# Building the one-hot of edge targets on GpSimd, in fourteen compares of 128x128, instead of on VectorE in one of 128x1792

## The chip, the cores and the metric

The kernel runs on one core of one Trainium2 chip. The metric is the device time of one execution in microseconds, lower is better. The engines are named as the profile names them: PE (TensorE, matrix products; PEld its weight loads), DVE (VectorE), ACT (ScalarE), POOL (GpSimd) and SP (SyncE, which here issues transfers). Each engine runs its own instruction list in order and waits for others by semaphores.

## The reference, cut to what matters

A graph of 6250 nodes and 200000 edges, sorted by target, goes through four layers of graph networks. The change lies in a stage that prepares lists of edges for all of them and also sums, per target node, the edge weights (the degrees of the first layer) and the number of edges:

```
deg = jax.ops.segment_sum(w_f, dst_f, num_segments=N)            # first layer
deg_inv_sqrt = jnp.where(deg > 0, jax.lax.rsqrt(deg), 0.0)
...
degree = jax.ops.segment_sum(jnp.ones((num_edges,), node_state.dtype), dst, num_segments=num_nodes)   # fourth layer
```

## The kernel before, in words

**Items.** The edges are cut into 112 groups of 1792: 128 partitions x `GC` = 14 edges, so that a chunk is 14 columns wide and each column holds one edge per partition. An item is a group and a window of 128 target nodes; a table `items_d` has for each item the window's first node, its group and a place in the lists. Here there are 112 items. The slot-list stage (its tiles are named `prep_...`) runs over them in a loop of 28 turns with `SL` = 4 items each; the buffers marked `par` are double, one for even and one for odd items.

**What each engine does for item k.**

- SP loads the item's four numbers into `itm` once DVE has added up the item two before it.
- POOL (lines 574 to 602) reads the group's number into a register, waits until item k - 2 is done with the double buffers, and posts the item: it copies the targets and keys of the group (`dg`, `kg`), subtracts the item's base (`off`, `kk`, `at`), copies the fields (`fld`, `w2`, `wm`) and raises `posted`: eight instructions, none wider than 84 elements.
- DVE (line 735 on) makes from them `OJ`, the one-hot of an edge's key over 98 places (L672), a comparison of the keys of one partition with each other (`twin`, L674 to L677), then for the item before the ranks (`cnt`, `pfx`, `prod`, `rank`, L691 to L698) and the one-hot of the ranks `OHr` (L699), adds up for the item two before what PE has summed (L712, L715), multiplies `OJ` with three parts of the weight (`OJF`, L724), and last makes `OHd` (L731), the one-hot of the edge's target in the window of 128: [128 partitions, 14 columns, 128].
- ACT multiplies `OJ` with two more fields (L616), 28 instructions per item.
- PE does `ranks` of item k (L805 to L810), `place` of item k - 1 (L820) and `degrees` of item k (L829): 14 products of `wm`, four columns wide (three parts of the weight, and ones), with `OHd`.

**What sets the order.** Everything is written out by hand; within an item DVE's instructions mostly wait for its own one before (`own.step`). DVE's first instruction of an item, `win` (L667), waits for `posted`; POOL's posting of item k waits, among others, for `product`, which PE's `degrees` raises, of item k - 2. `at`, the target minus the window's base, is kept twice side by side in bf16 so that DVE can compare two columns at a time with `iob`, the numbers 0 to 127 in bf16. `hotd` tells PE that `OHd` is there; `degrees` waits for it.

Of the kernel before, what the change touches and what calls it, by code (L numbers as in the profile page):

```python
# [26 lines left out]
BF16 = mybir.dt.bfloat16  # L27
# [3 lines left out]
ALU = mybir.AluOpType  # L31
# [4 lines left out]
P = 128  # L36
# [9 lines left out]
GC = 14  # L46
# [48 lines left out]
def passed(eng, tick):  # L95


    eng.sem_inc(tick, 1)


def over(ap, n):

    return ap.unsqueeze(2).to_broadcast([ap.shape[0], ap.shape[1], n])
# [7 lines left out]
def build(nc, x, xT, src, dst, edge_type, edge_weight, edge_attr, wpack, mats, rowpack, colpack, out):  # L111
    V = nc.vector
# [21 lines left out]
    def sb(ctx, name, shape, dt=F32):  # L134
        return ctx.enter_context(nc.sbuf_tensor(name, shape, dt))
# [6 lines left out]
    def sems(prefix, names):  # L142

        made = [nc.alloc_semaphore(name=f"{prefix}_{n}") for n in names.split()]
        in_stage.extend(made)
        return made
# [8 lines left out]
    with ExitStack() as whole:  # L155
# [5 lines left out]
        iota_row = sb(whole, "iota_row", [P, P])  # L161
# [45 lines left out]
        with ExitStack() as ctx:  # L207
# [11 lines left out]
            with nc.Block() as block:  # L219
                @block.sync  # L220
                def _(sp):
                    sp.dma_start(srcI[:], src).then_inc(src_in, 16)
                    sp.dma_start(dstI[:], dst).then_inc(dst_in, 16)
                    sp.dma_start(typI[:], edge_type).then_inc(typ_in, 16)
                    sp.dma_start(wgt[:], edge_weight).then_inc(wgt_in, 16)
                    sp.dma_start(HB[:], xT).then_inc(x_in, 16)
                    sp.dma_start(w0[:], mats[:, 0:D]).then_inc(small_in, 16)
                    sp.dma_start(cols[:], colpack).then_inc(small_in, 16)
                    sp.dma_start(wall[:], mats[:, D:2 * D]).then_inc(small_in, 16)
                    sp.dma_start(bias[:, 0:10, :].rearrange("p a n -> p (a n)"), rowpack.to_broadcast([P, 10 * D])).then_inc(small_in, 16)  # L230
                    sp.dma_start(wm2[:], mats[:, 2 * D:3 * D]).then_inc(w_in, 16)
                    sp.dma_start(wt_late[:], wpack[:, W_HEADS * P:NW * P]).then_inc(w_in, 16)
                    sp.dma_start(wt_early[:], wpack[:, 0:W_HEADS * P]).then_inc(w_in, 16)
                    sp.wait_ge(src_in, 16)
                    sp.dma_start(src_d, srcI[:]).then_inc(stored, 16)
                    sp.wait_ge(wgt_in, 16)
                    sp.dma_start(wgt_d, wgt[:]).then_inc(stored, 16)
                    sp.wait_ge(rowed, 1)
                    sp.dma_start(row_d, rowI[:]).then_inc(stored, 16)
                    sp.wait_ge(stored, 3 * 16)  # L240
                    sp.wait_ge(x_in, 16)
# [90 lines left out]
        with ExitStack() as ctx:  # L332
# [27 lines left out]
            product, taken, split = sems("h", "product taken split")  # L360
# [137 lines left out]
        with ExitStack() as ctx:  # L498
            ctx.callback(end_stage)
            itm = sb(ctx, "prep_itm", [P, SL, 4], I32)  # L500
            kk = sb(ctx, "prep_kk", [P, 2, GC])
            off = sb(ctx, "prep_off", [P, 2, GC], I32)
            at = sb(ctx, "prep_at", [P, 2, GC, 2], BF16)
            dg = sb(ctx, "prep_dg", [P, GC], I32)
            kg = sb(ctx, "prep_kg", [P, GC])
            wm = sb(ctx, "prep_wm", [P, 2, 4, GC], BF16)
# [16 lines left out]
            OHd = sb(ctx, "prep_OHd", [P, 2, GC, P], BF16)  # L523
            iob = sb(ctx, "prep_iob", [P, P], BF16)
# [15 lines left out]
            zeroed, posted, hotd, hot_key, scaled, wdone, prefix_ready, prefix_free, hot_rank, place_ready, place_free = sems(  # L540
                "prep", "zeroed posted hotd hot_key scaled wdone prefix_ready prefix_free hot_rank place_ready place_free")
            product, done, chain, final, turned, dsq, rooted, tidy, hscaled, stored, listed, filled, copied, cleared, over_ready = sems(
                "prep", "product done chain final turned dsq rooted tidy hscaled stored listed filled copied cleared over_ready")
# [3 lines left out]
            with nc.Block() as block:  # L547
# [26 lines left out]
                @block.gpsimd  # L574
                def _(pool):
                    pool.wait_ge(zeroed, 1)
                    n = pool.value_load(turns_to[0:1, NCH:NCH + 1], min_val=1, max_val=KCAP // SL)
                    with pool.Fori(0, n) as i:
                        for s in range(SL):
                            k, par = i * SL + s, s % 2  # L580
                            pool.wait_ge(item_ready[s], i * 16 + 16)
                            passed(pool, tick)
                            g = pool.value_load(itm[0:1, s, 2:3], min_val=0, max_val=NG - 1)
                            pool.wait_ge(hot_key, k + 1)
                            pool.wait_ge(scaled, k + 1)
                            pool.wait_ge(wdone, k + 1)
                            pool.wait_ge(product, k + 1)
                            pool.wait_ge(hotd, k + 1)
                            fg = FLD[:, ds(g, 1)].rearrange("p g f c -> p (g f) c")
                            nc.gpsimd.tensor_copy(dg[:], dstI[:, ds(g * GC, GC)])  # L590
                            nc.gpsimd.tensor_copy(kg[:], KEY0[:, ds(g * GC, GC)]).then_inc(taken, 1)
                            pool.wait_ge(taken, k + 1)
                            passed(pool, tick)
                            nc.gpsimd.tensor_scalar(off[:, par], dg[:], itm[:, s, 0:1], None, ALU.subtract)
                            nc.gpsimd.tensor_scalar(kk[:, par], kg[:], itm[:, s, 3:4], None, ALU.subtract)
                            nc.gpsimd.tensor_scalar(at[:, par], over(dg[:], 2), itm[:, s, 0:1], None, ALU.subtract)
                            nc.gpsimd.tensor_copy(fld[:, par], fg[:, 0:2, :])
                            nc.gpsimd.tensor_copy(w2[:, par].rearrange("p f c a -> p (f c) a"),
                                                  over(FLD[:, ds(g, 1), 2:5, :].rearrange("p g f c -> p (g f c)"), 2))
                            nc.gpsimd.tensor_copy(wm[:, par, 0:3], fg[:, 2:5, :]).then_inc(posted, 1)  # L600
                            pool.wait_ge(posted, k + 1)
                            passed(pool, tick)

                @block.scalar
                def _(act):
# [24 lines left out]
                def _(dve):  # L630
# [12 lines left out]
                                             op=ALU.is_gt))  # L643
# [9 lines left out]
                    def pairs(a2, n):  # L653
                        return a2.unsqueeze(2).to_broadcast([P, GC, n // 2, 2])

                    def halves(t):
                        return t.rearrange("p c (h a) -> p c h a", a=2)

                    def same_rows(b, n):
                        return b.rearrange("p (h a) -> p h a", a=2).unsqueeze(1).to_broadcast([P, GC, n // 2, 2])  # L660
# [64 lines left out]
                                                  in1=pairs(w2[:, par, a], BK), op=ALU.mult)  # L725
                        ins.then_inc(wdone, 1)

                    def window_hot(k, s):
                        par = s % 2
                        dve.wait_ge(product, k + 1)  # L730
                        V.tensor_tensor(out=halves(OHd[:, par]), in0=pairs(at[:, par], P), in1=same_rows(iob[:], P),  # L731
                                        op=ALU.is_equal).then_inc(hotd, 1)

                    n = dve.value_load(turns_to[0:1, NCH:NCH + 1], min_val=1, max_val=KCAP // SL)
                    with dve.Fori(0, n) as i:
                        own = Chain(dve, chain)
                        own.base = i * (SL * STEPS)
                        last = places(SL - 2)
                        for s in range(SL):
                            k = i * SL + s  # L740
                            now = places((s - 1) % SL)
                            key_hot(k, s, own)
                            rank_hot(k - 1, (s - 1) % SL, own, now)
                            rec_add(k - 2, (s - 2) % SL, own, last)
                            last = now
                            weigh_keys(k, s)
                            window_hot(k, s)
                        assert own.n == SL * STEPS
                        passed(dve, tick)
                    own = Chain(dve, chain)  # L750
# [22 lines left out]
                    for c in range(NCH):  # L773
                        hb = tiles3(HB[:, c * CW:(c + 1) * CW])
                        V.tensor_tensor(out=hb, in0=hb, in1=over(dinv[:, c * TC:(c + 1) * TC], D),
                                        op=ALU.mult).then_inc(hscaled, 1)
# [858 lines left out]
        with ExitStack() as ctx:  # L1635
# [7 lines left out]
            dg = sb(ctx, "dg", [2 * H, 2 * H])  # L1643
# [294 lines left out]
        def attention(name):  # L1938

            sl = FS  # L1940
            with ExitStack() as ctx:
# [25 lines left out]
                with nc.Block() as block:  # L1967
# [79 lines left out]
                    def _(dve):  # L2047
# [54 lines left out]
                        if name == "at":  # L2102
# [14 lines left out]


        _, (n_rounds,) = nc.values_load_multi_w_load_instructions(rounds[:], min_val=0, max_val=ROUNDS,
                                                                   bass_reorder=False)  # L2120
        with nc.If(n_rounds > 0):
# [137 lines left out]
```

## Time and profile before

| | |
|---|---|
| median of three runs | 11,653.7 us (11,648.06 to 11,654.15) |
| the profiled execution | 11,639.0 us |
| its span, first to last instruction | 11,637.2 us |
| slot-list stage | about 136 to 1546 us of the span |
| busy in the whole span: PE / DVE / ACT / POOL | 6130.5 / 5292.0 / 1478.4 / 5305.5 us |

The span is what the profile sees of an execution. Busy shares over the whole span mix stages with different limits; the one of the change is the stage given in the table, about an eighth of the time, and in it the four engines run side by side on different items.

### The profile page before, as it was taken

What the parts mean: (1) busy time and instruction counts of PE and PEld (TensorE: products, weight loads), DVE (VectorE), ACT (ScalarE), POOL (GpSimd) and SP (SyncE); (2) the same over time, 40 slices, a digit from 0 to 9 for tenths busy, and PEclk for the clock granted to TensorE, in tenths of its full rate; (3) what the DMA queues carried; (4) which work ended last, traced back from release to release, by engine and by line L of the source; (5) the groups of instructions that cost most, each with busy time, mean ns of one, the idle gap of its engine ahead of it and who ended that gap; (6) DMA issues with size and microseconds to landing.
All of it is one profiled execution on the core that took longest, in us unless ns stands there. A gap on an engine that the chain in (4) does not pass through costs nothing. (4 is left out here: it accounts for less than half of the span.)

```text
span 11637.2 us, 167508 instructions
## 1 busy us (share of the span) xinstructions
PE 6130.5 (53%) x61543; PEld 5290.9 (45%) x61544; DVE 5292.0 (45%) x6502; ACT 1478.4 (13%) x4112; POOL 5305.5 (46%) x6039
## 2 busy tenths in 40 slices
PE   4666669994233333333323333576999434444444
PEld 3333359992223233323323333575999334333433
DVE  7888878873111111121111111797888523222223
ACT  3666620001000000000000000121000001101101
POOL 1111100001677777767777777001000157777776
PEclk7777779996666666666666666555999666667766
DMA  1000032222222212221111111564222022222222
GB/s 43 0 0 0 0 70 83 83 96 77 60 62 61 62 54 56 61 67 48 49 49 48 49 49 46 206 259 167 93 93 93 31 61 72 69 70 72 72 69 65
DMA packets 323302, 804.88 MB, mean 69 GB/s; under 512 B 157396, under 2 KB 196094, under 8 KB 303518
## 3 DMA queue, kind: packets, MB, share of 16 engines
q1 hardware_dynamic: 148126, 429.92, 10.9%
q0 software_dynamic: 153216, 312.49, 10.3%
q10 hardware_dynamic: 21888, 61.54, 1.4%
q8 instruction: 42, 0.69, 0.0%
q14 instruction: 30, 0.25, 0.0%
HBM read 721.60 MB, written 81.99 MB: 69 GB/s over the span
## 5 line engine op out<-in xcount | busy, mean ns | idle before, releaser
L974 POOL DMA_INDIRECT ggnn_edges_G<-trans_d,ggnn_edges_rid x3136 | 3229.1, 1030 | 961.0 <-issue 917.3
L1066 PE MATMUL ggnn_edges_PS<-ggnn_edges_OH,ggnn_edges_G 128*128 128x128 f32 x6272 | 1182.2, 374 | 2627.9 <-DMA ggnn_edges_G<-trans_d,ggnn_edges_rid 2531.1
L1066 PEld LDWEIGHTS ggnn_edges_PS<-ggnn_edges_OH,ggnn_edges_G 128*128 128x128 f32 x6272 | 1141.7, 285 | 2673.0 <-issue 2673.0
L974 POOL DMA_INDIRECT mpnn_edges_G<-msg_d,mpnn_edges_rid x1568 | 1644.5, 1049 | 519.8 <-issue 483.0
L1033 DVE TENSOR_TENSOR acc<-acc,ggnn_edges_PS 128x128 f32 x224 | 64.7, 289 | 3077.0 <-PE ggnn_edges_PS L1066 3077.0
L1050 PE MATMUL mpnn_edges_PS<-wt_late,mpnn_edges_at 128*128 128x256 f32 x1568 | 528.6, 509 | 856.4 <-DVE mpnn_edges_G L1021 709.8
L616 ACT ACTIVATE prep_OJF<-prep_OJ,prep_fld 128x98 bf16<-128x98 bf16 x3136 | 849.0, 362 | 573.9 <-DVE prep_OJ L672 573.9
L1050 PEld LDWEIGHTS mpnn_edges_PS<-wt_late,mpnn_edges_at 128*128 128x128 f32 x1568 | 405.3, 266 | 958.8 <-DVE mpnn_edges_G L1021 729.5
L1021 DVE TENSOR_TENSOR mpnn_edges_G<-mpnn_edges_G,mpnn_edges_PS 128x1792 f32<-128x1792 f32 x112 | 226.3, 2021 | 1221.1 <-DMA mpnn_edges_G<-msg_d,mpnn_edges_rid 1186.9
L820 PE MATMUL prep_PS<-prep_OJF,prep_OHr 128*128 128x490 bf16 x1582 | 581.9, 550 | 228.7 <-DVE prep_OHr L699 228.7
L1245 PE MATMUL heads_GP<-heads_hd,heads_msg 128*128 128x128 f32 x4900 | 590.3, 277 | 0.0
L1245 PE MATMUL gcn_GP<-gcn_hd,gcn_msg 128*128 128x128 f32 x4900 | 590.3, 277 | 0.0
L1066 PE MATMUL mpnn_edges_PS<-mpnn_edges_OH,mpnn_edges_G 128*128 128x128 f32 x3136 | 420.9, 298 | 302.5 <-ACT mpnn_edges_G L947 302.5
L1245 PEld LDWEIGHTS heads_GP<-heads_hd,heads_msg 128*128 128x128 f32 x4900 | 562.8, 192 | 0.1
L1245 PEld LDWEIGHTS gcn_GP<-gcn_hd,gcn_msg 128*128 128x128 f32 x4900 | 562.8, 192 | 0.0
L590 POOL COPY prep_dg<-dstI 128x14 int32 x112 | 27.0, 241 | 1175.1 <-PE prep_PS L829 604.4
L1066 PEld LDWEIGHTS mpnn_edges_PS<-mpnn_edges_OH,mpnn_edges_G 128*128 128x128 f32 x3136 | 416.0, 214 | 312.7 <-issue 303.5
L999 DVE SCALAR_TENSOR_TENSOR ggnn_edges_OH<-dstI,ggnn_edges_itm,iota_row 128x1792 f32<-128x1792 f32 x224 | 465.6, 2089 | 171.2 <-issue 171.2
L1405 ACT ACTIVATE ggnn_edges_OH<-ggnn_edges_PS,bcol 128x896 f32<-128x896 f32 x14 | 14.1, 1007 | 3945.6 <-PE ggnn_edges_PS L1399 3945.6
L965 POOL COPY gcn_edges_rid<-gcn_edges_idx 128x14 int32 x2 | 0.4, 200 | 1108.8 <-DMA gcn_edges_itm<-items_d 1108.8
L1903 PE MATMUL ba_XP<-ba_A,ba_hsT 128*128 128x16 bf16 x7350 | 408.7, 174 | 161.0 <-DVE ba_hdT L1785 155.1
L1233 PE MATMUL gcn_GP<-gcn_H,gcn_hsT 128*128 128x128 bf16 x7350 | 444.1, 219 | 65.5 <-DVE gcn_hsT L1161 65.5
(444 smaller groups left out, 10469.4 us busy)
## 6 DMA issues: line engine op xcount, KB each, us to landing
ba_rows<-slot_d SPq DMA_DIRECT2D x50, 3136.0 KB, 11.3
HB<-slot_d SPq DMA_DIRECT2D x50, 1568.0 KB
heads_rows<-slot_d SPq DMA_DIRECT2D x50, 1568.0 KB
ggnn_edges_G<-trans_d,ggnn_edges_rid POOLq DMA_INDIRECT x3136, 2.5
mpnn_edges_at<-in_edge_attr SPq DMA_DIRECT2D x112, 448.0 KB, 3.5
trans_d<-gcn_edges_tb ACTq DMA_DIRECT2D x49, 512.0 KB, 2.7
trans_d<-ggnn_edges_tb ACTq DMA_DIRECT2D x49, 512.0 KB, 2.9
mpnn_edges_G<-msg_d,mpnn_edges_rid POOLq DMA_INDIRECT x1568, 2.5
```

The lines of the kernel that those rows point to most:

```text
L590: nc.gpsimd.tensor_copy(dg[:], dstI[:, ds(g * GC, GC)])
L616: ins = act.activation(OJF[:, par, c, f, :], OJ[:, par, c, :], ACT.Copy, scale=fld[:, par, f, c:c + 1])
L820: mm = pe.matmul(placed[par], OHr[:, par, c, :], OJF[:, par, c].rearrange("p f b -> p (f b)"), start=c == 0, stop=c == GC - 1)
L974: pool.indirect_dma_start(G[:, s, c, :], None, table, bass.IndirectOffsetOnAxis(ap=rid[:, s, c:c + 1].bitcast(U32), axis=0)).then_inc(gath ...
L999: oh = V.scalar_tensor_tensor(out=OH[:, s % 2], in0=over(dst_of[:, ds(g[s] * GC, GC)], P), scalar=itm[:, s, 0:1], in1=rows(iota_row[:], GC ...
L1021: V.tensor_tensor(out=ga, in0=ga, in1=ep, op=ALU.add).then_inc(summed, 1)
L1033: V.tensor_tensor(out=acc[:, ds(col, P)], in0=acc[:, ds(col, P)], in1=wp[s % 2], op=ALU.add).then_inc(added, 1)
L1050: mm = pe.matmul(ep[:, q, :], at_[:, s, q, :], W(W_M1E, 2), start=True, stop=True)
L1066: mm = pe.matmul(wp[s % 2], G[:, s, c, :], OH[:, s % 2, c, :], start=c == 0, stop=c == GC - 1)
L1233: mm = pe.matmul(odd if b == 12 else gp[par][:, b], hsT[:, par, b, :], H3[:, a, j * P:(j + 1) * P], start=a == 0, stop=a == 2)
L1245: mm = pe.matmul(accp, msg[:, par, b, :], hd[:, par, b, :], start=j == 0, stop=j == NT - 1)
L1903: pe.matmul(xp[u][:, b], hsT[:, par, b, :], A3[:, first_of[u] + b, a, :], start=a == 0, stop=False, skip_group_check=True)
```

## The change

POOL makes `OHd`. Behind the posting of an item it issues 14 compares, one for each column: the row of numbers 0 to 127, `iota_row` in fp32, against one number per partition, that column of `at`. `at` is now kept once and in fp32. The last of the 14 raises `hotd`. DVE's `window_hot` is gone, and with it its wait for `product`; that wait is among those that POOL has ahead of the posting.

```diff
-            at = sb(ctx, "prep_at", [P, 2, GC, 2], BF16)
+            at = sb(ctx, "prep_at", [P, 2, GC])
...
-                            nc.gpsimd.tensor_scalar(at[:, par], over(dg[:], 2), itm[:, s, 0:1], None, ALU.subtract)
+                            nc.gpsimd.tensor_scalar(at[:, par], dg[:], itm[:, s, 0:1], None, ALU.subtract)
...
                             pool.wait_ge(posted, k + 1)
                             passed(pool, tick)
+                            for c in range(GC):
+                                ins = nc.gpsimd.tensor_scalar(OHd[:, par, c, :], iota_row[:], at[:, par, c:c + 1], None, ALU.is_equal)
+                            ins.then_inc(hotd, 1)
...
-                    def window_hot(k, s):
-                        par = s % 2
-                        dve.wait_ge(product, k + 1)
-                        V.tensor_tensor(out=halves(OHd[:, par]), in0=pairs(at[:, par], P), in1=same_rows(iob[:], P),
-                                        op=ALU.is_equal).then_inc(hotd, 1)
-
...
                             weigh_keys(k, s)
-                            window_hot(k, s)
```

On DVE, at the end of the first item of a loop turn, the program before has L731 between the products with the weights (L724) and the three register reads that open the next item (`TENSOR_LOAD`, each with two short register instructions, `ISA`):

```order
L724 TENSOR_TENSOR prep_OJF<-prep_OJ,prep_w 128x14x98 x3
L731 TENSOR_TENSOR prep_OHd<-prep_at,prep_iob 128x1792
L682 TENSOR_LOAD prep_itm
L682 ISA x2
L683 TENSOR_LOAD prep_itm
L683 ISA x2
L684 TENSOR_LOAD prep_itm
L684 ISA x2
L667 TENSOR_SCALAR prep_win<-prep_off 128x14
```

In the changed program, where lines behind the POOL part are numbered otherwise (L724 is now L727, L667 now L670), the reads follow the products at once; nothing else on DVE changes its place:

```order
L727 TENSOR_TENSOR prep_OJF<-prep_OJ,prep_w 128x14x98 x3
L685 TENSOR_LOAD prep_itm
L685 ISA x2
L686 TENSOR_LOAD prep_itm
L686 ISA x2
L687 TENSOR_LOAD prep_itm
L687 ISA x2
L670 TENSOR_SCALAR prep_win<-prep_off 128x14
```

On POOL, at the end of the posting of the same item, the difference of the two programs, with the next item's register read (L583) behind it; the compares stand between one item's posting and the next:

```order
-L596 TENSOR_SCALAR prep_at<-prep_dg,prep_itm 128x28
+L596 TENSOR_SCALAR prep_at<-prep_dg,prep_itm 128x14
 L597 ISA
 L597 COPY prep_fld<-FLD 128x28
...
 L598 COPY prep_w<-FLD 128x84
 L600 COPY prep_wm<-FLD 128x42
+L604 TENSOR_SCALAR prep_OHd<-iota_row,prep_at 128x128 x14
 L583 TENSOR_LOAD prep_itm
 L583 ISA x2
```

One row of one wide compare has gone from DVE, and one row of 14 narrow ones has come to POOL, behind the instruction that raises `posted`.

## Rows read from the trace of the kernel before

**Rows 1.** Table by stretches; busy us of each engine, granted clock, DMA share, GB/s.

```profile
136.00:1546.00 1410.00, 892.15 (x6540) 479.76 (x6541) 1228.23 (x2139) 848.95 (x3136) 259.51 (x896) 0.74 0.01 1
```

**Rows 2.** L731 by its line: count, duration ns min/median/max, first and last start us.

```profile
L731 DVE TENSOR_TENSOR prep_OHd<-prep_at,prep_iob x112: 1081/1085/1086, 151.1 to 1529.8; 128x1792 bf16<-128x1792 bf16 x112
```

**Rows 3.** Timeline of DVE, one item: start us, us, engine line op names xcount [idle before].

```profile
736.72 0.18 DVE L667 TENSOR_SCALAR prep_win<-prep_off 128x14 int32<-128x14 int32 x1 [1.16 <-issue]
736.93 0.19 DVE L668 SCALAR_TENSOR_TENSOR prep_key<-prep_win,prep_kk 128x28 bf16<-128x28 int32 x1
737.15 0.87 DVE L672 TENSOR_TENSOR prep_OJ<-prep_key,prep_iob 128x1372 bf16<-128x1372 bf16 x1
737.95 0.35 DVE L674 TENSOR_TENSOR prep_twin<-prep_key 128x196 f32<-128x196 bf16 x1
738.33 0.36 DVE L676 TENSOR_TENSOR prep_twin<-prep_twin,prep_lower 128x196 f32<-128x196 f32 x1
...
739.93 0.87 DVE L695 TENSOR_TENSOR prep_prod<-prep_OJ,prep_pfx 128x1372 bf16<-128x1372 bf16 x1 [0.15 <-DVE prep_pfx L692]
...
742.45 0.19 DVE L698 TENSOR_TENSOR prep_rank<-prep_rank,prep_within 128x28 bf16<-128x28 f32 x1
742.67 1.09 DVE L699 TENSOR_TENSOR prep_OHr<-prep_rank,prep_iob 128x1792 bf16<-128x1792 bf16 x1
743.68 0.17 DVE L702 TENSOR_TENSOR prep_RK<-prep_RK,prep_rank 128x14 bf16 x1
...
745.46 2.44 DVE L724 TENSOR_TENSOR prep_OJF<-prep_OJ,prep_w 128x1372 bf16<-128x1372 bf16 x3 [0.30 <-DVE acc L715]
747.81 1.08 DVE L731 TENSOR_TENSOR prep_OHd<-prep_at,prep_iob 128x1792 bf16<-128x1792 bf16 x1
748.82 0.17 DVE L667 TENSOR_SCALAR prep_win<-prep_off 128x14 int32<-128x14 int32 x1
```

**Rows 4.** DVE's sequencer, end of the last register read: loop turn, then inside a turn.

```profile
L684 DVEq SEQ_ASSERT  x2: 23/23/23, 734.6 to 736.5; - x2
...
L684 DVEq SEQ_ASSERT  x1: 23/23/23, 747.6 to 747.6; - x1
```

**Rows 5.** Timeline of POOL, the posting of one item, DVE mostly elsewhere.

```profile
712.66 0.20 POOL L590 COPY prep_dg<-dstI 128x14 int32 x1 [9.02 <-DVE prep_OJ L672]
...
713.20 0.33 POOL L594 TENSOR_SCALAR prep_off<-prep_dg,prep_itm 128x14 int32<-128x14 int32 x1 [0.20 <-POOL prep_kg L591]
713.50 0.33 POOL L595 TENSOR_SCALAR prep_kk<-prep_kg,prep_itm 128x14 f32<-128x14 f32 x1
...
714.10 0.21 POOL L597 CAST prep_fld<-FLD 128x28 f32 x1
714.24 0.26 POOL L598 COPY prep_w<-FLD 128x84 bf16 x1
714.44 0.22 POOL L600 COPY prep_wm<-FLD 128x42 bf16 x1
```

**Rows 6.** Costliest groups, POOL's long instructions ahead of the stage: busy, mean ns.

```profile
L373 POOL TENSOR_TENSOR acc<-wgt,FLD 128x1568 f32<-128x1568 f32 x1 | 3.2, 3206 | 0.1
...
L372 POOL CAST FLD<-wgt 128x1568 bf16<-128x1568 f32 x1 | 1.5, 1491 | 0.0
```

**Rows 7.** Timeline of DVE and POOL where both have work.

```profile
702.35 0.88 DVE L695 TENSOR_TENSOR prep_prod<-prep_OJ,prep_pfx 128x1372 bf16<-128x1372 bf16 x1 [0.15 <-DVE prep_pfx L692]
702.39 0.89 POOL L597 CAST prep_fld<-FLD 128x28 f32 x1
...
703.23 0.25 POOL L598 COPY prep_w<-FLD 128x84 bf16 x1
```

**Rows 8.** L695 by its line: duration ns min/median/max.

```profile
L695 DVE TENSOR_TENSOR prep_prod<-prep_OJ,prep_pfx x113: 873/874/992, 143.1 to 1532.7; 128x1372 bf16<-128x1372 bf16 x113
```

**Rows 9.** Timeline of PE, the `degrees` of one item.

```profile
723.52 0.95 PE L829 MATMUL prep_PS<-prep_OHd,prep_wm 128*4 128x128 bf16 x14
```

**Rows 10.** POOL's sequencer by line L583: duration ns min/median/max.

```profile
L583 POOLq TENSOR_LOAD <-prep_itm x112: 283/287/298, 136.7 to 1505.8; - x112
```

## The prediction

> **What bounds the stage now.** After the page I read the table by stretches: the change touches only the slot-list stage, from 136 to 1546 us, 1410 of the 11637.2 us of the span [rows 1]. In it DVE is busy 1228 us, PE 892, ACT 849 and POOL 260. The first and last start of the instruction that is moved give the pace: 111 steps in 1378.7 us, so 12.42 us an item [rows 2]. The timeline of one item then shows why it is DVE's pace: from `win` (L667) at 736.72 to the next at 748.82 its instructions stand one behind another, with gaps of at most 0.3 us, all waits on its own results; only at the turn of the loop, once in four items, does it stand 1.16 us for "issue" [rows 3]. That turn is DVE's sequencer, which reads six table entries into registers: it ends them at 736.5 us, just ahead of `win`; inside the turn it reads three, and ends at 747.6, just ahead of `OHd`'s end [rows 4]. POOL does eight short instructions per item and stands idle the rest, 9.02 us ahead of the item shown [rows 5].
>
> **What leaves DVE.** One 128x1792 compare, L731. It lasts 1.08 us, but the next instruction starts 1.01 us after it [rows 3], so 1.01 us is what DVE gives back. In the three of four items inside a turn that is a full gain: the three register reads end at 747.6, before L724 ends (745.46 + 2.44 = 747.90), and are covered without L731 too. At the turn it is nothing: the six reads start when L724's first instruction has been issued, not when L731 ends, and `win` stays at 736.7; the idle time becomes 1.16 + 1.01. So DVE alone could run at 12.42 - 0.75 x 1.01 = 11.66 us an item, and the most that the change can win is 84 x 1.01 = 85 us.
>
> **What POOL gets.** Fourteen compares of 128x128 per item, 1568 in all, behind the eight instructions it has; `at` becomes 14 wide instead of 28, worth nothing (both kinds start 0.30 us apart). Unhindered, the eight take from 712.66 to 714.66, 2.00 us, and the wait on `posted` costs 0.20 us more, as the like wait on `taken` does ahead of L594 [rows 5]. For the compares the trace has no row of this shape. From below: the same instruction with 14 elements, 0.30 us from start to start [rows 5]. To this comes the cost of 114 more elements. POOL's long cast runs at 1491/1568 = 0.95 ns an element, its two-input subtract at 3206/1568 = 2.04 ns [rows 6]; so a compare costs 0.41 us by the cast and 0.53 us by the subtract, and 0.30 if elements cost nothing. I take 0.41, since the compare streams one tensor, like the cast: 14 x 0.41 = 5.7 us, and POOL's own work is 2.0 + 0.2 + 5.7 = 7.9 us an item (6.4 and 9.6 at the ends).
>
> The GPSIMD Engine Reference of the Trainium skill (section 3.1) puts a tight loop at about 1.8 cycles an element at 1.2 GHz; by that a compare would be an estimated 0.47 us, and the item 0.9 us longer than in my sum. No run here shows it for this shape yet.
>
> **What the two engines cost each other.** 7.9 us would fit under 11.66. But the trace shows POOL standing still while DVE runs an instruction with two SBUF inputs: the cast L597 started 0.04 us after DVE's product L695 and lasted 0.89 us, until 0.05 us after the product's end; the next POOL instruction started 0.84 us later [rows 7], against 0.14 us (714.10 to 714.24) when DVE was elsewhere [rows 5]. So POOL lost 0.70 us of the product's 0.88; the other 0.18 us is its own start-up, done meanwhile. The reverse is small: L695 took 874 ns in the median and 992 at most over 113 [rows 8].
>
> The Trainium skill, page SBUF — State Buffer, section Who interferes with whom, gives this as a rule: such a DVE instruction and a GpSimd instruction that reads SBUF exclude each other, and the later one waits for the whole of the earlier one. The trace agrees for POOL behind DVE (0.89 against 0.21 us) and much less for DVE behind POOL (0.12 us at most).
>
> In one item the DVE stretches of this kind that remain are [rows 3]: L668 0.19, L672 with L674 1.15, L676 0.36, L695 0.87, L698 0.19, L699 with L702 1.18, L724 2.44: 6.38 us in seven stretches. Less 0.2 us of hidden start-up for each of the five long ones, and the two short ones whole, POOL loses 5.0 us. So POOL needs 7.9 + 5.0 = 12.9 us an item, more than DVE's 11.66 and more than the 12.42 of now. **The bound moves from DVE to POOL**: 0.5 x 112 = 56 us more.
>
> **What hangs on it.** `posted` for an item now comes behind the compares of the item before, and `win` on DVE waits for it; before, POOL had posted and stood idle long before DVE came to it. DVE would idle there about a microsecond, and the turn's idle hides in it. PE's `degrees` now waits for POOL's last compare; behind it are `ranks` of the next item, whose result DVE reads only an item later, so nothing follows. `degrees` itself takes 0.95 us [rows 9] and so releases POOL's posting two items on, with an item to spare. POOL's read of the group number (a load of 0.287 us) [rows 10] I cost at nothing: its sequencer can do it while the compares queued before it run. Without that cover it is 0.287 x 112 = 32 us more.
>
> **Sum.** The profiled execution took 11,639.0 us, 14.7 less than the median of the runs, 11,653.7. 11,639.0 + 56 = 11,695; as a median, 11,710 us.
>
> **Rivals.**
> 1. *DVE stays the bound, faster.* At the new pace of 11.66 a compare may cost (11.66 - 5.0 - 2.2)/14 = 0.32 us; below it the whole 85 us are won: 11,569 as a median, like the times that follow. For it: POOL sits idle 1150 of 1410 us, and reads of 128 elements may hide better behind DVE's stretches than short ones do. Against: 0.30 us is already the spacing with 14 elements. The point of no change is (12.42 - 5.0 - 2.2)/14 = 0.37 us; between the two a part is won.
> 2. *Within 0.2%.* That is 23 us, about what a measurement here can tell from none: a compare of 0.36 to 0.39 us. It also comes about if DVE stays the bound but each of its seven stretches starts behind a POOL read, 0.12 us each: 7 x 0.12 x 112 = 94 us lost for 85 won.
> 3. *Strict exclusion.* With 128 elements POOL's reads may leave no start-up hidden: 7.9 + 6.4 = 14.3 us an item, +210 us, 11,864. For it, the complete stand-still of POOL; against, L695's 0.12 us, which says that POOL holds the way only for a part of its instruction. A compare at the subtract's rate (0.53 us) gives nearly the same by another way: 9.6 + 5.0 = 14.6, +244 us, 11,898.
>
> **Chances.** Forecast (slower, up to 11,800) 0.40; rival 3 and beyond 0.20; rival 2 0.15; rival 1, wholly or in part, 0.25. So faster 0.25, same 0.15, slower 0.60. The two ends of a compare's price reach from 11,569 (0.30 us, where DVE's floor stops it) to 11,898; I take 11,560 to 11,880, which leaves out about one case in ten, most of it above. The slower cases alone reach from 11,677 to 11,900.
>
> **What the profile of the changed kernel would show.** The compare's start-to-start spacing where DVE runs a reduce or reads PSUM: 0.41 us. Long POOL compares, 0.6 to 2.5 us, exactly under the instructions that are now L672, L695, L699 and L724. POOL busy nearly throughout the stage, with no wait of 9 us. `win` on DVE released by POOL's L600, about a microsecond an item. The stage about 56 us longer, everything behind it unchanged. Wrong it would be if `win` still follows L724 without a wait on POOL (rival 1), or if POOL goes on under the two-input instructions.

## The result, and the profile after

The changed kernel takes 11,777.2 us in the median of six runs (11,767.9 to 11,780.2) against 11,653.3 for the kernel before in the same runs: a ratio of 1.0106, 95% interval 1.0093 to 1.0119. It is 124 us slower; 56 us were forecast. The profiled execution took 11,763.6 us.

From the page: the span; the busy time of each engine; the group of the new compares with busy us and mean ns of one, then idle time ahead of them.

```profile
span 11761.9 us, 168964 instructions
...
PE 6168.5 (52%) x61543; PEld 5333.1 (45%) x61544; DVE 5238.6 (45%) x6390; ACT 1478.4 (13%) x4112; POOL 6521.3 (55%) x7607
...
L604 POOL TENSOR_SCALAR prep_OHd<-iota_row,prep_at 128x128 bf16<-128x128 f32 x1568 | 1238.5, 807 | 22.8 <-POOL prep_wm L600 22.8
```

The table by stretches (busy us of PE, PEld, DVE, ACT, POOL with counts, granted clock, DMA share, GB/s), in the stretch of [rows 1] and in one that holds the whole stage now:

```profile
136.00:1546.00 1410.00, 850.53 (x6004) 474.04 (x6004) 1081.79 (x1867) 786.65 (x2907) 1363.25 (x2284) 0.70 0.01 0
136.00:1666.00 1530.00, 917.75 (x6498) 508.62 (x6499) 1173.87 (x2024) 848.95 (x3136) 1472.34 (x2464) 0.71 0.00 0
```

POOL, which was busy 260 of 1410 us [rows 1], is now busy 1363. The instruction that opens DVE's work on the degrees after the loop starts at 1676.95 us instead of 1548.21, so the stage is 128.7 us longer; about 4 us come back behind it, and I did not follow where.

`win`, the first instruction of an item on DVE (now L670), by its line: count, duration in ns, first and last start; and below it what DVE waited for ahead of it (us in all, times).

```profile
L670 DVE TENSOR_SCALAR prep_win<-prep_off x112: 174/175/176, 140.9 to 1647.3; 128x14 int32<-128x14 int32 x112
...
  POOL prep_wm L600: 214.4, 112
```

Its 111 steps take 1506.4 us: 13.57 us an item instead of 12.42 [rows 2], and 112 x 1.15 = 129 us, the whole lengthening of the stage. It waits for POOL's L600 in every item, 1.9 us each; the 1.16 us for "issue" at the turn [rows 3] are gone. POOL, from its first item on, waits for no other engine: its only waits are about 0.2 us ahead of L594 and of L604 in each item, both on results of its own. So POOL sets the pace.

Timeline of DVE for one item (start, duration, engine, line):

```profile
711.08 0.17 DVE L670 TENSOR_SCALAR prep_win<-prep_off 128x14 int32<-128x14 int32 x1 [1.84 <-POOL prep_wm L600]
...
711.51 0.87 DVE L675 TENSOR_TENSOR prep_OJ<-prep_key,prep_iob 128x1372 bf16<-128x1372 bf16 x1
712.30 0.35 DVE L677 TENSOR_TENSOR prep_twin<-prep_key 128x196 f32<-128x196 bf16 x1
...
714.29 0.97 DVE L698 TENSOR_TENSOR prep_prod<-prep_OJ,prep_pfx 128x1372 bf16<-128x1372 bf16 x1 [0.15 <-DVE prep_pfx L695]
...
716.92 0.35 DVE L701 TENSOR_TENSOR prep_rank<-prep_rank,prep_within 128x28 bf16<-128x28 f32 x1
717.30 1.09 DVE L702 TENSOR_TENSOR prep_OHr<-prep_rank,prep_iob 128x1792 bf16<-128x1792 bf16 x1
718.31 0.17 DVE L705 TENSOR_TENSOR prep_RK<-prep_RK,prep_rank 128x14 bf16 x1
...
720.08 2.67 DVE L727 TENSOR_TENSOR prep_OJF<-prep_OJ,prep_w 128x1372 bf16<-128x1372 bf16 x3 [0.30 <-DVE acc L718]
724.59 0.17 DVE L670 TENSOR_SCALAR prep_win<-prep_off 128x14 int32<-128x14 int32 x1 [1.84 <-POOL prep_wm L600]
```

Timeline of POOL in the same item: eight of its instructions, each as it stands alone.

```profile
711.86 1.19 POOL L604 TENSOR_SCALAR prep_OHd<-iota_row,prep_at 128x128 bf16<-128x128 f32 x1
...
713.02 0.60 POOL L604 TENSOR_SCALAR prep_OHd<-iota_row,prep_at 128x128 bf16<-128x128 f32 x1
...
713.60 0.59 POOL L604 TENSOR_SCALAR prep_OHd<-iota_row,prep_at 128x128 bf16<-128x128 f32 x1
...
714.76 0.98 POOL L604 TENSOR_SCALAR prep_OHd<-iota_row,prep_at 128x128 bf16<-128x128 f32 x1
...
716.87 0.60 POOL L604 TENSOR_SCALAR prep_OHd<-iota_row,prep_at 128x128 bf16<-128x128 f32 x1
717.45 1.43 POOL L604 TENSOR_SCALAR prep_OHd<-iota_row,prep_at 128x128 bf16<-128x128 f32 x1
...
720.59 1.68 POOL L604 TENSOR_SCALAR prep_OHd<-iota_row,prep_at 128x128 bf16<-128x128 f32 x1
...
722.22 0.59 POOL L590 COPY prep_dg<-dstI 128x14 int32 x1
```

Undisturbed, one compare follows the other after 0.58 us (713.02 to 713.60). The compare of 711.86 stood under L675 and L677 until 713.02: 0.58 us lost. The one of 714.76 stood under L698 and the next started at 715.71 (0.37 lost), the one of 717.45 under L702 and L705 (next at 718.86, 0.83 lost), the one of 720.59 under L727 (next at 722.22, 1.05 lost), and the copy behind it once more (0.39 lost). That is 3.2 us of the 13.51 that this item takes; the other 10.3 are POOL's own work: 14 x 0.58 = 8.1 and 2.2 of posting and its wait. Each of these instructions started when such a DVE stretch was already running, and lost what was left of it but for 0.1 to 0.2 us; under L727, which is three instructions, the compare got through between the second and the third (at 721.80), so that the copy met only the third. A compare that is under way when a DVE stretch begins goes on: the one of 716.87 ran into L701 (716.92), and the next followed after the usual 0.58 us, while L701 took 0.35 us. Over the whole stage, the 448 compares that a DVE stretch met in this way lost nothing in the median.

DVE pays as well. Three of its lines (duration ns min/median/max):

```profile
L698 DVE TENSOR_TENSOR prep_prod<-prep_OJ,prep_pfx x113: 873/970/978, 144.2 to 1661.5; 128x1372 bf16<-128x1372 bf16 x113
...
L701 DVE TENSOR_TENSOR prep_rank<-prep_rank,prep_within x113: 188/352/355, 146.8 to 1664.0; 128x28 bf16<-128x28 f32 x113
...
L727 DVE TENSOR_TENSOR prep_OJF<-prep_OJ,prep_w x336: 858/952/1018, 150.0 to 1658.0; 128x1372 bf16<-128x1372 bf16 x168
```

L698 took 970 ns in the median instead of 874 [rows 8], the short L701 352 instead of 190 (then L698) [rows 3], each of L727's three 952 instead of 868 (then L724). Together it is about half a microsecond an item, hidden in the wait at `win`.

### The profile page after: what moved, and what is told of

Read it like the earlier page. It is cut to its first block and busy times, and to the rows that moved or that the text cites. A ratio compares the mean times of both kernels' runs of the same rounds, so it can differ in the third digit from the quotient of the medians.

```text
span 11761.9 us, 168964 instructions
## 1 busy us (share of the span) xinstructions
PE 6168.5 (52%) x61543; PEld 5333.1 (45%) x61544; DVE 5238.6 (45%) x6390; ACT 1478.4 (13%) x4112; POOL 6521.3 (55%) x7607
## 5 line engine op out<-in xcount | busy, mean ns | idle before, releaser
L604 POOL TENSOR_SCALAR prep_OHd<-iota_row,prep_at 128x128 bf16<-128x128 f32 x1568 | 1238.5, 807 | 22.8 <-POOL prep_wm L600 22.8
```

The lines of the kernel that those rows point to most:

```text
L604: ins = nc.gpsimd.tensor_scalar(OHd[:, par, c, :], iota_row[:], at[:, par, c:c + 1], None, ALU.is_equal)
```

## The experiments

The numbers of lines in each kernel are its own; the names of the tiles tell the instruction.

### One-hot left out

```diff
-                            for c in range(GC):
-                                ins = nc.gpsimd.tensor_scalar(OHd[:, par, c, :], iota_row[:], at[:, par, c:c + 1], None, ALU.is_equal)
-                            ins.then_inc(hotd, 1)
+                            pool.sem_inc(hotd, 1)
```

> No engine makes the one-hot of targets: DVE's compare and POOL's 14 compares are both left out, POOL only raises the semaphore (so the degrees are wrong, everything else has its work). It shows what DVE gives back when POOL costs nothing. Theory 'the loop turn keeps its share': the register reads at the turn are not hidden any more, so only three items of four win 1.01 us: 11.66 us an item, 85 us less than before, about 11,568 us. Rival 'every item wins': 112 x 1.01 = 113 us less, about 11,540 us.

Measured: 11,570.5 us, ratio to before 0.9922 (0.9905 to 0.9938). `win` by its line, and its wait:

```profile
L669 DVE TENSOR_SCALAR prep_win<-prep_off x112: 165/169/177, 143.1 to 1436.5; 128x14 int32<-128x14 int32 x112
...
  issue: 57.4, 27
```

111 steps in 1293.4 us are 11.65 us an item; the wait for "issue" at the turn is 57.4/27 = 2.1 us, where the prediction had 1.16 + 1.01. The turn keeps its share, and DVE had 85 us to give, not 113.

### Seven compares

```diff
-                            for c in range(GC):
+                            for c in range(GC // 2):
```

> POOL makes only 7 of the 14 compares, the other half of the one-hot is left out (degrees wrong). Theory 'POOL's work is the bound': 2.3 us of posting + 7 x 0.58 + about 3 us stalled under DVE = 9.4 us an item, less than DVE's pace, so DVE is the bound again at 11.7 to 12.1 us (its own pace of 11.66 and what POOL's reads slow it by): 11,570 to 11,620 us. Rival 'the place of the posting is the cost' (DVE waits because posting stands behind compares, however many): 'win' still waits for POOL in every item and the time stays above the kernel before, 11,660 or more.

Measured: 11,597.4 us, 0.9945 (0.9928 to 0.9961). `win`, and POOL's largest wait (us in all, times, longest):

```profile
L671 DVE TENSOR_SCALAR prep_win<-prep_off x112: 160/166/232, 142.7 to 1456.0; 128x14 int32<-128x14 int32 x112
...
  issue: 52.4, 27
```

```profile
POOL prep_dg L590 <- PE prep_PS L826: 364.2, 95, 7.8
```

An item takes 11.83 us. `win` waits for the loop's turn only, though the posting stands behind compares here as well, and POOL has 364 us to spare. So it is the amount of POOL's work that counts, not the place of the posting. The 0.18 us above 11.65 are what seven compares cost DVE.

### DVE without its products with the weight

```diff
-                        for a in range(3):
-                            ins = V.tensor_tensor(out=halves(OJF[:, par, :, 2 + a, :]), in0=halves(OJ[:, par]),
-                                                  in1=pairs(w2[:, par, a], BK), op=ALU.mult)
-                        ins.then_inc(wdone, 1)
+                        dve.sem_inc(wdone, 1)
```

> As the changed kernel, but DVE leaves out its three products with the weight (2.44 us an item of instructions with two SBUF inputs; the lists get no weights). Theory 'POOL is the bound and loses time under DVE's two-input instructions': POOL lost 1.4 us an item there, so the item shrinks from 13.51 to about 12.1 us, 160 us less than the changed kernel: about 11,617 us. Rival 'POOL's own work alone, or its handshakes, set the pace': DVE had 1.84 us to spare at 'win' already, so taking more from DVE changes nothing: about 11,777 us.

Measured: 11,624.4 us, 0.9969 (0.9957 to 0.9982) of before.

```profile
L670 DVE TENSOR_SCALAR prep_win<-prep_off x112: 174/175/321, 140.9 to 1487.6; 128x14 int32<-128x14 int32 x112
...
  POOL prep_wm L600: 238.3, 83
```

12.13 us an item, 1.44 less than the changed kernel, which is what its timeline showed as lost under L727 (1.05 + 0.39). DVE now waits even longer at `win`, 2.9 us each in the 83 items in which the profile names POOL, and POOL itself still waits for no other engine ahead of its posting; and still the kernel is faster than the changed one, by the two ratios 0.0137 x 11,653 = 160 us: work that DVE had time for cost the kernel time, because POOL stood still under it.

### Seven forms of POOL's instruction

Two compares of each form, in one item:

```diff
+                            for c in range(2, 4):
+                                nc.gpsimd.tensor_scalar(OHd[:, par, c, 0:64], iota_row[:, 0:64], at[:, par, c:c + 1], None, ALU.is_equal)
...
+                            for c in range(4, 6):
+                                nc.gpsimd.tensor_scalar(OHd[:, par, c, :], iota_row[:], at[:, par, c:c + 1], None, ALU.subtract)
...
+                            for c in range(6, 8):
+                                nc.gpsimd.tensor_scalar(OHd[:, par, c, :], iob[:], at[:, par, c:c + 1], None, ALU.is_equal)
...
+                            for c in range(8, 10):
+                                nc.gpsimd.tensor_scalar(OHd[:, par, c, :], iota_row[:], 5.0, None, ALU.is_equal)
...
+                            for c in range(10, 12):
+                                nc.gpsimd.tensor_copy(OHd[:, par, c, :], iota_row[:])
...
+                            for c in range(12, 14):
+                                ins = nc.gpsimd.tensor_scalar(OHd[:, par, c, 0:14], iota_row[:, 0:14], at[:, par, c:c + 1], None, ALU.is_equal)
```

> The 14 compares take seven forms, two of each (degrees wrong): as it is (128 wide, fp32 in, number per partition, is_equal, bf16 out, spacing 0.58 us); 64 wide; subtract in place of is_equal; bf16 in place of fp32 input; a constant in place of the number per partition; a copy with cast; 14 wide. Undisturbed durations (minimum) tell which part makes 0.58 us out of the predicted 0.41. If it is elements: 64 wide halfway between 14 wide (0.30) and 128 wide. If it is the number per partition: the constant form falls to 0.4 or less. If it is the compare: subtract is at 0.41. If it is the fp32 read: bf16 is at 0.45 or less. The copy should be 0.25 (0.14 and 114 x 0.95 ns).

The kernel took 11,669.1 us in a single run; what counts are the durations in its trace. Duration ns min/median/max by line, in this order: as it is, 64 wide, subtract, bf16 input, constant, copy, 14 wide.

```profile
L604 POOL TENSOR_SCALAR prep_OHd<-iota_row,prep_at x224: 603/623/1695, 143.3 to 1535.3; 128x128 bf16<-128x128 f32 x112
...
L606 POOL TENSOR_SCALAR prep_OHd<-iota_row,prep_at x224: 437/439/1392, 145.2 to 1536.9; 128x64 bf16<-128x64 f32 x112
...
L608 POOL TENSOR_SCALAR prep_OHd<-iota_row,prep_at x224: 604/615/1293, 146.0 to 1537.9; 128x128 bf16<-128x128 f32 x112
...
L610 POOL TENSOR_SCALAR prep_OHd<-prep_iob,prep_at x224: 597/603/1129, 147.8 to 1539.7; 128x128 bf16<-128x128 bf16 x112
...
L612 POOL TENSOR_SCALAR prep_OHd<-iota_row x224: 527/528/1053, 149.1 to 1540.9; 128x128 bf16<-128x128 f32 x112
...
L614 POOL CAST prep_OHd<-iota_row x224: 291/294/1182, 150.8 to 1542.3; 128x128 bf16<-128x128 f32 x112
...
L616 POOL TENSOR_SCALAR prep_OHd<-iota_row,prep_at x224: 317/324/327, 151.3 to 1542.8; 128x14 bf16<-128x14 f32 x112
```

The minima of 14, 64 and 128 elements are 317, 437 and 603 ns: 2.4 to 2.6 ns for each element more, nearly on a straight line. Neither the compare (subtract: 604) nor the fp32 read (bf16: 597) makes it, and the number per partition is worth 0.08 us (constant: 527). The copy of the same 128 elements takes 291 ns. It is the kind of instruction: a `TENSOR_SCALAR` on POOL costs 2.5 ns an element where the cast of [rows 6] cost 0.95.

### Ten columns on POOL, four on DVE

`at` is kept in both forms, POOL makes the first 10 columns and DVE the others as before; `degrees` waits for both.

```diff
-                            for c in range(GC):
+                            for c in range(10):
...
+                        V.tensor_tensor(out=halves(OHd[:, par, 10:GC]),
+                                        in0=at2[:, par, 10:GC].unsqueeze(2).to_broadcast([P, m, P // 2, 2]),
...
+                                        op=ALU.is_equal).then_inc(hotv, 1)
```

> POOL compares 10 of the 14 columns, DVE the other 4 with one compare of 128x512 as it did before (whole computation). POOL: 2.5 us of posting (one short instruction more) + 10 x 0.58 + about 3 us stalled = 11.3 us an item, under DVE's pace. DVE: 11.65 us (measured with no one-hot at all) + about 0.2 that POOL's reads cost it + 0.33 in three items of four = 12.1 us, 0.3 under the 12.42 of the kernel before: about 35 us less than before, 11,620 us. Rival 'contention grows with every compare': 0.4 to 0.5 us more on DVE, and the time is that of the kernel before, 11,650 to 11,660.

Measured: 11,638.1 us against 11,654.8, 0.9986 (0.9977 to 0.9995).

```profile
L672 DVE TENSOR_SCALAR prep_win<-prep_off x112: 174/253/348, 140.5 to 1503.8; 128x14 int32<-128x14 int32 x112
```

```profile
POOL prep_dg L591 <- PE prep_PS L838: 2.0, 4, 0.6
```

12.28 us an item, between the two expectations. POOL waits for PE only 2.0 us in the whole stage, so it is at its limit here too: with 2.5 + 5.8 = 8.3 us of its own it stood about 4.0 us under DVE, not 3. DVE and POOL are level.

### Seven and seven

The same with 7 in place of 10.

> The same with 7 columns on POOL and 7 on DVE (128x896). DVE: 11.83 us (measured with seven compares on POOL and none on DVE) + 0.55 in three items of four = 12.24 us: 20 us less than before, about 11,637 us. If the turn of the loop hid nothing of DVE's part: 12.38 us and no difference to before.

Measured: 11,638.3 us, 0.9987 (0.9978 to 0.9996).

```profile
L672 DVE TENSOR_SCALAR prep_win<-prep_off x112: 158/164/254, 140.7 to 1505.4; 128x14 int32<-128x14 int32 x112
```

```profile
POOL prep_dg L591 <- PE prep_PS L838: 290.4, 71, 5.2
```

12.29 us an item with POOL idle 290 us ahead of its posting: here DVE is the bound, as its sum said (12.24). These two are the versions that do the whole computation and beat both kernels, by 17 us or 0.14%, less than a measurement of few runs could tell.

### Two wide instructions

```diff
+                            nc.gpsimd.tensor_tensor(out=OHd[:, par], in0=rows(iota_row[:], GC), in1=over(at[:, par], P),
+                                                    op=ALU.subtract).then_inc(apart, 1)
+                            pool.wait_ge(apart, k + 1)
+                            passed(pool, tick)
+                            nc.gpsimd.tensor_scalar(OHd[:, par], OHd[:, par], 0.0, None, ALU.is_equal).then_inc(hotd, 1)
```

> POOL makes the one-hot with two wide instructions in place of 14 (whole computation): the difference of all 1792 targets and numbers into the one-hot's tile, then a compare of 1792 elements with 0 in place. Its own work: 1792 x 2.04 ns = 3.7 us and about 1792 x 2.5 ns + 0.3 = 4.8 us, 8.5 us against 8.1 for the 14. What tells apart is who waits for whom when one POOL instruction is long. 'Each waits for the whole of the other's instruction' (strict exclusion): DVE's two-input instructions stand up to 4 us, the item is the sum of the exclusive times, 2.2 + 8.5 + 6.4 = about 17 us, 500 us more than before. 'POOL waits only where it starts, and holds the way shortly': DVE keeps its instructions' times within 0.2 us, POOL loses about 1 us, 11.9 us an item: 50 to 60 us less than before, about 11,600. 'POOL stands whenever DVE reads twice, in the middle of an instruction too': 2.2 + 8.5 + 3 to 5 us = 14 to 15.5 us, 11,830 to 12,000.

Measured: 12,094.1 us, 1.0376 (1.0360 to 1.0392): 16.6 us an item. `win`, and L707, a short instruction of DVE with two inputs, by their lines:

```profile
L672 DVE TENSOR_SCALAR prep_win<-prep_off x112: 160/169/224, 139.7 to 1983.1; 128x14 int32<-128x14 int32 x112
...
L707 DVE TENSOR_TENSOR prep_RK<-prep_RK,prep_rank x113: 164/3397/3405, 155.6 to 2000.8; 128x14 bf16 x113
```

Timeline of POOL and DVE:

```profile
807.63 3.18 POOL L603 TENSOR_TENSOR prep_OHd<-iota_row,prep_at 128x1792 bf16<-128x1792 f32 x1 [0.19 <-POOL prep_wm L600]
807.70 3.34 DVE L681 TENSOR_TENSOR prep_twin<-prep_twin,prep_lower 128x196 f32<-128x196 f32 x1
811.02 4.73 POOL L607 TENSOR_SCALAR prep_OHd<-prep_OHd 128x1792 bf16<-128x1792 bf16 x1 [0.20 <-POOL prep_OHd L603]
811.07 0.36 DVE L682 TENSOR_REDUCE prep_within<-prep_twin 128x14 f32<-128x196 f32 x1
...
812.28 2.90 DVE L700 TENSOR_TENSOR prep_prod<-prep_OJ,prep_pfx 128x1372 bf16<-128x1372 bf16 x1 [0.15 <-DVE prep_pfx L697]
...
828.28 4.02 POOL L603 TENSOR_TENSOR prep_OHd<-iota_row,prep_at 128x1792 bf16<-128x1792 f32 x1 [0.19 <-POOL prep_wm L600]
829.18 3.15 DVE L707 TENSOR_TENSOR prep_RK<-prep_RK,prep_rank 128x14 bf16 x1
```

Now DVE stands behind POOL as well. L681, which takes 0.36 us by itself, here started 0.07 us behind POOL's subtract and lasted 3.34 us: it ended at 811.04, the subtract at 810.81. L707, 14 elements wide, took 3.15 us and ended at 832.33, within 0.03 us of the subtract that it started under. The reduce L682 ran beside POOL's compare in its usual 0.36 us, and then L700 stood behind that compare; it ended at 815.18, so if it did all of its own 0.87 us at the end, it was let go about 1.4 us before the compare's end at 815.75. Which of DVE's instructions stand differs from item to item: L707 does in most (3.4 us in the median), while L681 and L700 keep their usual times in the median (0.36 and 0.88 us). The time comes near the 17 us forecast for strict exclusion, but not as the sum of the two engines' exclusive times, for POOL now idles: 242 us in the whole stage ahead of its posting for PE's `degrees` alone.

### Half as wide

```diff
-                                ins = nc.gpsimd.tensor_scalar(OHd[:, par, c, :], iota_row[:], at[:, par, c:c + 1], None, ALU.is_equal)
+                                ins = nc.gpsimd.tensor_scalar(OHd[:, par, c, 0:P // 2], iota_row[:, 0:P // 2], at[:, par, c:c + 1], None, ALU.is_equal)
```

> As the changed kernel, with the 14 compares only 64 elements wide (the upper half of the window is left out, degrees wrong). A compare then costs about 0.42 us, nearly the 0.41 that the prediction took for 128 elements, so the run shows the prediction's other number by itself, the time that POOL stands under DVE. With the predicted 5.0 us an item: 2.2 + 5.9 + 5.0 = 13.1 us, slower than before by 75 us, about 11,730. With the 3.2 us that the changed kernel shows: 11.3 us for POOL, so DVE is the bound at 11.85 to 12.0 us: 50 to 65 us less than before, 11,590 to 11,605.

Measured: 11,591.9 us, 0.9950 (0.9933 to 0.9966).

```profile
L604 POOL TENSOR_SCALAR prep_OHd<-iota_row,prep_at x1568: 430/437/1575, 143.7 to 1475.4; 128x64 bf16<-128x64 f32 x196
```

```profile
L671 DVE TENSOR_SCALAR prep_win<-prep_off x112: 160/174/286, 143.7 to 1467.6; 128x14 int32<-128x14 int32 x112
```

11.93 us an item. A compare lasts 437 ns, 0.41 from start to start where it is undisturbed (709.75 to 710.16 us; at 128 elements it is 597 ns and 0.58), so the price is the predicted one, and the kernel is 61 us faster than before, not 75 slower: POOL loses at most 11.93 - 2.2 - 5.7 = 4.0 us an item under DVE, not 5.0. It is no version to keep, since the reference lets a group span more than 64 targets.

## Why the prediction was wrong

The direction and the range held, and the bound did move from DVE to POOL; the size did not hold, 56 us forecast and 124 measured, and two terms of the sum were wrong. By its steps:

- **DVE's pace as the bound, and 1.01 us to give back in three items of four**: held. Without any one-hot an item takes 11.65 us against 11.66 forecast, and the kernel 11,570.5 us against 11,569.
- **A compare costs 0.41 us**: this step failed. It costs 0.58, above even the upper end of 0.53. I took the cast of [rows 6] as the nearest row because it streams one tensor too; the seven forms show that the kind of instruction sets the price, 2.5 ns an element against 0.95. The trace of before held nearer rows, the same instruction at 14 and at 28 elements (duration ns min/median/max):

```profile
L594 POOL TENSOR_SCALAR prep_off<-prep_dg,prep_itm x112: 328/330/1031, 138.3 to 1509.4; 128x14 int32<-128x14 int32 x112
...
L596 POOL TENSOR_SCALAR prep_at<-prep_dg,prep_itm x112: 349/357/1044, 138.9 to 1510.0; 128x28 bf16<-128x28 int32 x112
```

  27 ns for 14 elements are 1.9 ns each, which gives 0.30 + 114 x 1.9 ns = 0.52 us. I had looked at these two and dismissed their difference because their starts lie equally far apart. POOL's own work is 10.3 us an item, not 7.9. The estimate from the GPSIMD Engine Reference of the Trainium skill (section 3.1), 0.47 us, was nearer than mine and still low. Section 4.1 of that page of the Trainium skill calls one-input work on GpSimd roughly line-rate, which the cast agrees with (0.95 ns an element [rows 6]) and the compare does not (2.5 ns).
- **POOL loses 5.0 us under DVE**: that POOL stands still held, and so did the 0.2 us of hidden start-up; this step failed in charging POOL each DVE stretch from its first moment. The changed kernel shows 3.2 us, the split by ten 4.0, the half-wide compares at most 4.0. The cast of [rows 7] started 0.04 us behind the product and so lost nearly all of it, but where compares of 0.58 us follow one another, one is under way when a stretch begins, and goes on: only the next one stands, for what is left. Under L698, which began at 714.29, the next compare started at 714.76 and lost 0.37 us. By stretches the prediction had 0.95 us for L675 with L677, 0.16 for L679, 0.67 for L698, 0.98 for L702 with L705 and 2.24 for L727 (by their numbers in the changed kernel), and the item shown has 0.58, 0, 0.37, 0.83 and 1.44.
- **The sum** was then 7.9 + 5.0 = 12.9 where it is 10.3 + 3.2 = 13.5; the two errors have opposite signs, and the first is the larger. At the price that I took, the second error alone would have turned the result: the half-wide compares, at just that price, are faster than before by 61 us. The sign of my forecast rested on a loss that I put too high, so that it came out right was luck.
- **`win` on DVE released by POOL**: held in all 112 items, 1.9 us each instead of about one. POOL's register read, put at nothing, held too: L590 starts at 722.22, while the compare of 720.59 is still ending.
- **Rival 3, strict exclusion**: at 128 elements it does not set the time: leaving out the 2.44 us of products gave back 1.44. The other way to that rival's time, a dear compare, did come about (0.58 us, above its 0.53), but with 3.2 us lost in place of 5.0 the item stayed at 13.5 us, under its 14.6. With POOL's wide instructions DVE stands behind POOL too. The page SBUF — State Buffer of the Trainium skill (section Who interferes with whom) calls the SBUF ports that DVE and GpSimd share an exclusive lock; the trace agrees where L707 took 3.15 us instead of 0.17, and less where L700 was let go about 1.4 us early.

## What to carry to other kernels

Work moved to an engine that stands idle pays only if that engine can run while the one relieved runs; here over half of the time that POOL could use lay under DVE's two-input instructions (6.38 of 11.66 us), and the sum to make is its own work plus the time in which it stands, counted from where its next instruction would start and not from where the other engine's begins. Price an instruction by rows of the same kind at two sizes, and not by the row that moves the most similar amount of data. When an engine is past its limit after the move, split the work: with ten of the fourteen columns POOL was just at its limit and the kernel slightly faster than before, though no more so than with seven.

## What the runs showed of the hardware that I had not expected

- A `TENSOR_SCALAR` on POOL costs about 0.28 us and 2.5 ns an element (0.317, 0.437 and 0.603 us at 14, 64 and 128 elements), for subtract and compare (0.604 and 0.603) and for fp32 and bf16 input (0.603 and 0.597) alike, while a cast of 128 elements takes 0.291 us.
- A DVE instruction with two SBUF inputs that started behind POOL's wide two-input subtract stood until about its end (3.34 us instead of 0.36, 3.15 instead of 0.17), and behind the wide compare until about 1.4 us before its end, while a reduce on DVE ran beside POOL undisturbed at 0.36.
- A POOL compare that started under such a DVE instruction lost what was left of that instruction but for about 0.2 us (1.03 us left, 0.83 lost); one that was under way when the DVE instruction started lost nothing, and DVE's lasted longer instead (0.35 us for L701 instead of 0.19).
- Taking 2.44 us of work from an engine that was not the bound (DVE waited 1.9 us in every item) made the kernel 160 us faster.
